# Pair weights by one broadcast row instead of 31 loads, a reload of x in column pieces, and 8 staging slots, in a two-layer recommender kernel on one core

**Trace summary.** The page is one execution under the profiler, slowest core; times in us unless marked ns, Lnnn a source line. Parts: engine busy times, 40 slices in busy tenths (PEclk is TensorE's granted clock), DMA queues, the critical chain, the costliest instruction groups (busy, mean ns, idle before and its releaser), DMA issues. The chain is left out here.

```text
span 498.4 us, 7278 instructions
## 1 busy us (share of the span) xinstructions
PE 485.6 (97%) x2328; PEld 407.2 (82%) x2328; DVE 347.4 (70%) x589; ACT 167.5 (34%) x291; POOL 154.9 (31%) x121
## 2 busy tenths in 40 slices
PE   8899699999999999999999999999999999999996
PEld 8899688888888888888887888888888888888883
DVE  3996489789957996689976944752685564642576
ACT  4542263424111311253233212422423472342321
POOL 3950199974444434477980000000000000000000
PEclk9999799999999999999999999999999999999999
DMA  9999443940292009622791075059004000000000
GB/s 229 325 222 236 133 128 99 224 100 1 53 236 51 0 18 251 151 75 74 171 245 28 2 212 126 0 113 221 3 6 163 16 1 1 0 0 0 1 1 2
DMA packets 30643, 48.81 MB, mean 98 GB/s; under 512 B 2928, under 2 KB 9108, under 8 KB 30616
## 3 DMA queue, kind: packets, MB, share of 16 engines
q1 hardware_dynamic: 17816, 27.50, 21.3%
q10 hardware_dynamic: 12800, 20.97, 18.8%
HBM read 48.46 MB, written 0.01 MB: 97 GB/s over the span
## 5 line engine op out<-in xcount | busy, mean ns | idle before, releaser
L488 PE MATMUL ps<-x_hl,w_hl 128*128 128x512 f32 (+1 forms) x576 | 213.3, 370 | 6.3 <-DVE x_hl L651 5.4
L490 PE MATMUL ps<-x_hl,w_hl 128*128 128x512 f32 (+1 forms) x576 | 212.4, 369 | 0.0
L489 PE MATMUL ps<-x_hl,w_hl 128*128 128x512 f32 (+1 forms) x576 | 211.6, 367 | 0.0
L488 PEld LDWEIGHTS ps<-x_hl,w_hl 128*128 128x128 f32 x576 | 109.7, 191 | 25.1 <-issue 5.1
L490 PEld LDWEIGHTS ps<-x_hl,w_hl 128*128 128x128 f32 x576 | 109.7, 191 | 18.2
L489 PEld LDWEIGHTS ps<-x_hl,w_hl 128*128 128x128 f32 x576 | 109.8, 191 | 18.1
L366 ACT CAST x_hl<-xT 128x512 fp32r<-128x512 f32 (+1 forms) x96 | 56.1, 585 | 155.3 <-PE ps L490 80.1
L651 DVE TENSOR_TENSOR x_hl<-xT,x_hl 128x512 fp32r<-128x512 f32 (+1 forms) x96 | 67.7, 706 | 50.2 <-ACT x_hl L366 49.3
L325 POOL TENSOR_TENSOR w_hl<-h,w_hl 128x512 fp32r<-128x512 f32 x48 | 69.9, 1466 | 37.7 <-ACT w_hl L360 35.4
L651 DVE TENSOR_TENSOR x_hl<-h,x_hl 128x512 fp32r<-128x512 f32 (+1 forms) x48 | 39.5, 827 | 27.5 <-ACT x_hl L366 26.4
L640 DVE STREAM_TRANSPOSE xT<-x_raw 128x512 f32<-128x512 f32 x80 | 52.8, 690 | 7.1 <-DMA x_raw<-in_r_x_dram 7.0
(11 more groups left out here) (91 smaller groups left out, 344.1 us busy)
## 6 DMA issues: line engine op xcount, KB each, us to landing
x_raw<-in_r_x_dram ACTq DMA_DIRECT2D x16, 1024.0 KB, 16.1
h<-in_L_rec_W_dram SPq DMA_DIRECT2D x48, 256.0 KB, 7.1
x_raw<-in_r_x_dram SPq DMA_DIRECT2D x8, 1024.0 KB, 10.1
x_raw<-in_r_x_dram ACTq DMA_DIRECT2D x4, 512.0 KB, 8.9
x_raw<-in_r_x_dram SPq DMA_DIRECT2D x4, 512.0 KB, 10.2
x_raw<-in_L_rec_W_dram SPq DMA_DIRECT2D x1, 2048.0 KB, 9.1
x_raw<-in_r_x_dram ACTq DMA_DIRECT2D x8, 128.0 KB, 7.1
x_raw<-in_r_x_dram SPq DMA_DIRECT2D x8, 128.0 KB, 8.8
```

The lines of the kernel that those rows point to most:

```text
L488: pe.matmul(acc, w_hi_ap, x_hi_ap, start=start, stop=False)
L489: pe.matmul(acc, w_hi_ap, x_lo_ap, start=False, stop=False)
L490: return pe.matmul(acc, w_lo_ap, x_hi_ap, start=False, stop=stop)
```

**Timings so far.**

| | before |
|---|---|
| median of 3 runs | 498.15 us (496.71 to 498.76) |
| profiled execution, its own time | 500.21 us |
| its span in the profile | 498.4 us |
| PE busy | 485.6 us, 97% |
| DVE busy | 347.4 us, 70% |
| ACT busy | 167.5 us, 34% |
| POOL busy | 154.9 us, 31% |
| DMA | 48.81 MB, mean 98 GB/s |

**Computes.**

```python
B, N_FEAT, D = (2048, 32, 64)
HID1, HID2, HOF = (1024, 512, 64)
gram = jnp.einsum('bnd,bmd->bnm', x, x)
pairs = gram[:, _IU, _JU]                 # the 496 pairs i < j
flat = x.reshape(x.shape[0], -1)          # 2048 x 2048
h = _batchnorm(jax.nn.relu(flat @ W1 + b1), g1, beta1)
h = _batchnorm(jax.nn.relu(h @ W2 + b2), g2, beta2)
hof = h @ W3 + b3
inter = jnp.concatenate([hof, pairs], axis=1)
return inter @ Wc + bc                    # Wc: 64 + 496 weights
```

**Change tried.** The 496 pair weights come in one load that puts the whole row on all 128 partitions (`wc_pairs`, in the place of `sum_in`). POOL, behind the low parts of the first half of W1, multiplies each row of the triangle by a mask column that is 1 on that row's four partitions (`row_is`) and writes the products into a 32 x 32 field that it has zeroed (`c_rows_of`); DVE adds that field up over the rows into `c_raw`, and the rest of `build_c` is as it was. The second half of tile 1's x is loaded in two column pieces: the left one once half of pass v = 1 is transposed, the right one when all of it is. Both later splittings of W1 (that of v = 2, which takes the first half of the outputs anew in the usual order of rows, and that of v = 5, which takes the second half) use 8 staging slots, where the one of v = 5 had 4. On SP, two loads of W1 stand ahead of the third part of x instead of behind it, and SP takes over two of ACT's four quarters in two later reloads of x.

```diff
@@ -48,7 +48,7 @@
 M2 = H2 // P
 XT_SLOTS = 8
 HL_SLOTS = 4
-W_STAGE = 4
+W_STAGE = 8
 PROD = 2
 BLKS = NT // 32
 HB = NT // 2
@@ -57,9 +57,12 @@
 V_END = V_B + TILES
 LAG = HL_SLOTS
 WARM_UP = 22
-WC_EARLY = 20
+NC = NF * (NF - 1) // 2
 C_AT = KT - 6
-X_PART2_AT = 6
+X_PART2_AT = 8
+X_HALF1_AT = 6
+LEFT_AT = 5
+LEFT, RIGHT = slice(0, NT // 2), slice(NT // 2, NT)
 PARTS = ((0, 4), (4, 8), (8, KT))
 PART_OF = [i for i, (lo, hi) in enumerate(PARTS) for _ in range(lo, hi)]
 TURNED_EARLY = KT // 2
@@ -74,6 +77,9 @@
 
         def sem(name):
             return ctx.enter_context(nc.semaphore(name))
+
+        def row(tiles):
+            return tiles.rearrange("p n c -> p (n c)")
 
 
         w_hl = sb("w_hl", [P, KT, 2, HALF], FP32R)
@@ -92,6 +98,9 @@
         c_full = setup[:, 0, P:2 * P].rearrange("p (j e) -> p j e", e=DK)
         ones = sb("ones", [P, P])
         c_raw = sb("c_raw", [P, NF])
+        row_is = sb("row_is", [P, NF])
+        wc_pairs = sum_in[:, 0, 0:NC]
+        c_rows_of = row(setup[:, 2:TILES, :]).rearrange("p (i j) -> p i j", j=NF)
         c_mask = sb("c_mask", [P, DK])
         c_hl = sb("c_hl", [P, 2, P], FP32R)
         NPAR = 3 * K2 + 3 * M2
@@ -141,10 +150,12 @@
 
         x_part = [[sem(f"x_part{h}{i}") for i in range(len(PARTS))] for h in range(2)]
         x_first = sem("x_first")
+        x_left = sem("x_left")
         x_loaded = sem("x_loaded")
         w_loaded = [sem(f"w_loaded{k}") for k in range(KT)]
         w2_loaded = sem("w2_loaded")
         c_loaded = sem("c_loaded")
+        c_rows = sem("c_rows")
         par_loaded = sem("par_loaded")
         l3_loaded = sem("l3_loaded")
         y_stored = sem("y_stored")
@@ -194,7 +205,6 @@
         w1_v = W1.rearrange("(i t e) n -> t i e n", t=KT, e=DK)
         VE = [K2 // 2, K2 // 2]
         W_FROM = (0, 2, V_B)
-        W_STAGES = (KT, 2 * W_STAGE, W_STAGE)
         AT_W2 = list(range(TURNED_EARLY + 1, KT, 2))
 
         def turned_slot(many, k):
@@ -207,7 +217,7 @@
 
             if w == 0:
                 return h1[:, k // TILES, k % TILES, :]
-            return h1[:, K2 - 2 if w == 2 or k % W_STAGES[w] >= W_STAGE else K2 - 1, k % W_STAGE, :]
+            return h1[:, K2 - 1 - k % W_STAGE // TILES, k % TILES, :]
 
         def w1_rows(w, k):
 
@@ -225,34 +235,26 @@
                               x_v[0, :, HALVES[half], P * lo + q * wide:P * lo + (q + 1) * wide]
                               ).then_inc(x_part[half][part], 16)
 
-        def load_x(eng, n, quarters, done, groups=slice(0, BLKS)):
+        def load_x(eng, n, quarters, done, groups=slice(0, BLKS), cols=slice(0, NT)):
 
             for q in quarters:
-                eng.dma_start(x_raw[32 * q:32 * q + 32, groups, :],
-                              x_v[n, :, groups, q * NT:(q + 1) * NT]).then_inc(done, 16)
+                eng.dma_start(x_raw[32 * q:32 * q + 32, groups, cols],
+                              x_v[n, :, groups, q * NT + cols.start:q * NT + cols.stop]).then_inc(done, 16)
 
         def reload_x(eng, v, n, quarters, done=x_loaded, groups=slice(0, BLKS)):
             eng.wait_ge(turned, v * KT)
             load_x(eng, n, quarters, done, groups)
 
-        def row(tiles):
-            return tiles.rearrange("p n c -> p (n c)")
-
         block = ctx.enter_context(nc.Block())
 
         @block.sync
         def _(sp):
             def load_w1(w, k):
-                if w and k >= W_STAGES[w]:
-
-                    sp.wait_ge(w_hi, w * KT + k - W_STAGES[w] + 1)
-                    sp.wait_ge(w_lo, w * KT + k - W_STAGES[w] + 1)
+                if w and k >= W_STAGE:
+
+                    sp.wait_ge(w_hi, w * KT + k - W_STAGE + 1)
+                    sp.wait_ge(w_lo, w * KT + k - W_STAGE + 1)
                 sp.dma_start(w_stage(w, k), w1_rows(w, k)).then_inc(w_loaded[k], 16)
-
-            def load_wc(i):
-                at = HO + i * (2 * NF - i - 1) // 2
-                src = Wc[at:at + NF - 1 - i, :].rearrange("a o -> o a").to_broadcast([DK, NF - 1 - i])
-                sp.dma_start(c_raw[DK * i:DK * i + DK, i + 1:NF], src).then_inc(c_loaded, 16)
 
             load_w1(0, 0)
             load_part(sp, 0, 0, (0, 1))
@@ -272,26 +274,26 @@
                 sp.dma_start(par_rows[3 * K2 + i * M2:3 * K2 + (i + 1) * M2, :],
                              v.rearrange("(m p) -> m p", p=P)).then_inc(par_loaded, 16)
 
-            sp.wait_ge(pool_set, 1)
-            for i in range(WC_EARLY):
-                load_wc(i)
+            sp.dma_start(wc_pairs, Wc[HO:HO + NC, :].rearrange("a o -> o a").to_broadcast([P, NC])).then_inc(c_loaded, 16)
             reload_x(sp, 1, 1, (0, 1), x_first, HALVES[0])
-            for k in range(W_STAGE):
+            for k in range(TILES):
                 load_w1(1, k)
-            for i in range(WC_EARLY, NF - 1):
-                load_wc(i)
-            reload_x(sp, 2, 1, (0, 1), x_loaded, HALVES[1])
+            sp.wait_ge(turned, KT + KT // 2)
+            load_x(sp, 1, (0, 1), x_left, HALVES[1], LEFT)
+            sp.wait_ge(turned, 2 * KT)
+            load_x(sp, 1, (0, 1), x_loaded, HALVES[1], RIGHT)
 
             sp.wait_ge(c_split, 2)
-            for k in range(W_STAGE, KT):
+            for k in range(TILES, KT):
                 load_w1(1, k)
+            reload_x(sp, TILES - 1, TILES - 2, (0, 1))
             reload_x(sp, TILES, TILES - 1, (0, 1))
             reload_x(sp, V_B, 0, (0, 1))
             sp.wait_ge(w_hi, 2 * KT)
             sp.wait_ge(w_lo, 2 * KT)
             for k in range(KT):
                 load_w1(2, k)
-            with sp.Fori(2, TILES) as n:
+            with sp.Fori(1, TILES) as n:
                 reload_x(sp, n + V_B, n, (0, 1))
 
             sp.wait_ge(turned, V_END * KT)
@@ -308,13 +310,30 @@
 
         @block.gpsimd
         def _(pool):
-            pool.memset(c_raw[:, :], 0.0).then_inc(pool_set, 1)
             pool.memset(ones[:, :], 1.0).then_inc(pool_set, 1)
             pool.memset(ident, 0.0).then_inc(pool_set, 1)
             pool.memset(eps_c[:, :], EPS).then_inc(pool_set, 1)
-            pool.wait_ge(pool_set, 4)
+            pool.wait_ge(pool_set, 2)
             pool.affine_select(out=ident, in_=ident, compare_op=ALU.not_equal, fill=1.0, base=0,
                                pattern=[[-1, P]], channel_multiplier=1).then_inc(pool_set, 1)
+
+            pool.affine_select(out=row_is[:, :], in_=ones[:, 0:NF], compare_op=ALU.is_ge, fill=0.0, base=0,
+                               pattern=[[-DK, NF]], channel_multiplier=1).then_inc(pool_set, 1)
+            pool.wait_ge(pool_set, 5)
+            pool.affine_select(out=row_is[:, :], in_=row_is[:, :], compare_op=ALU.is_ge, fill=0.0, base=DK - 1,
+                               pattern=[[DK, NF]], channel_multiplier=-1).then_inc(pool_set, 1)
+            pool.memset(row(setup[:, 2:TILES, :]), 0.0).then_inc(pool_set, 1)
+
+            def fill_c():
+
+                pool.wait_ge(pool_set, 7)
+                pool.wait_ge(c_loaded, 16)
+                at = 0
+                for i in range(NF - 1):
+                    n = NF - 1 - i
+                    pool.tensor_scalar(c_rows_of[:, i, i + 1:NF], wc_pairs[:, at:at + n], row_is[:, i:i + 1], None,
+                                       ALU.mult).then_inc(c_rows, 1)
+                    at += n
 
             def lo_of_w1(w, k):
 
@@ -334,6 +353,7 @@
 
             for k in range(KT):
                 lo_of_w1(0, k)
+            fill_c()
             for k in range(KT):
                 lo_of_w1(1, k)
                 x_plus_lo(2, k)
@@ -350,7 +370,7 @@
             load_part(act, 0, 0, (2, 3))
             load_part(act, 0, 1, (2, 3))
 
-            act.wait_ge(pool_set, 2)
+            act.wait_ge(pool_set, 1)
             act.copy(warm[:, :], ones[:, 0:1])
 
             def hi_of_w1(w, k):
@@ -422,14 +442,18 @@
                 hi_of_w1(0, k)
                 if k == 1:
                     load_part(act, 0, 2, (2, 3))
-                if X_PART2_AT <= k < X_PART2_AT + len(PARTS):
-                    load_part(act, 1, k - X_PART2_AT, (2, 3))
+                if X_HALF1_AT <= k < X_HALF1_AT + len(PARTS):
+                    load_part(act, 1, k - X_HALF1_AT, (2, 3))
                 hi_of_x(0, k, True, slice(0, HB), first=True)
             reload_x(act, 1, 1, (2, 3), x_first, HALVES[0])
             for k in range(KT):
                 hi_of_x(1, k, True, slice(HB, NT))
+                if k == LEFT_AT:
+                    act.wait_ge(turned, KT + KT // 2)
+                    load_x(act, 1, (2, 3), x_left, HALVES[1], LEFT)
                 if k == KT // 2:
-                    reload_x(act, 2, 1, (2, 3), x_loaded, HALVES[1])
+                    act.wait_ge(turned, 2 * KT)
+                    load_x(act, 1, (2, 3), x_loaded, HALVES[1], RIGHT)
                 if k == KT - 2:
                     act.wait_ge(c_built, 2)
                     act.copy(c_hl[:, 0, :], c_full[:, :, :].rearrange("p j e -> p (j e)")).then_inc(c_split, 1)
@@ -441,7 +465,7 @@
```

(16 more changed lines are left out.)

**Estimate beforehand.** TensorE was taken as the limit everywhere but in one gap before tile 1; of 7.4 us lost there, 2.9 would remain, a gain of about 4.5 us, giving 493.7 us, range 490.8 to 496.5.

**Effect.** Change in run time: -0.79%.

| | before | after |
|---|---|---|
| median | 497.77 us of 5 runs (496.71 to 498.76) | 493.63 us of 5 runs (492.98 to 494.68) |
| profiled execution, its own time | 500.21 us | 493.63 us |
| its span | 498.4 us | 491.9 us |
| pass v = 1 begins on PE | 34.47 us | 35.20 us |
| first transpose of tile 1's x on DVE | 56.29 us | 52.45 us |

The ratio of the two is 0.9921, with a 95% interval of 0.9899 to 0.9942: the kernel is faster by 4.1 us. All of it is won before tile 1 begins; behind that point the two profiles agree within 0.3 us. The profiled execution of before was 2.4 us longer than the median of its runs, so the two profiles differ by more (6.5 us) than the medians do.

The account below looks back on a forecast made before the run.

Parts of the forecast that it names:

- The wait for the weights would go: DVE before tile 1: one load, issued early, replaces its 7.63 us wait, until 46.05 us, for the 31 weight loads.
- POOL's 31 operations done before DVE asked at 46 us: POOL has 27.2 us free before tile 1, so 31 small operations should fit before DVE asks.
- where 1 to 2 had been allowed: DVE's new reduction over the spread weights: perhaps 1 to 2 us, ahead of need.
- Tile 1's x would land at 54.5 to 55.5 us: Before step 14: x lands not much earlier than DVE's wait until 56.29 us, leaving TensorE 1 to 2 us idle.
- about 1 us around the pair matrix: TensorE before tile 1: about 1 us more stays lost around C, beside the idle time before step 14.
- the bytes are the same and the queues were busy: Transfers of tile 1's x: the ground given for expecting x not much earlier, although its left piece starts sooner.
- 4.5 us of 7.4: TensorE before tile 1: of 7.4 us lost, 4.3 idle and 3.1 slow, all but 2.9 is won.
- No gain from the 8 staging slots: Later parts of the kernel: they only shift, TensorE hardly waits there, and the 8 stages should be worth nothing.
- The strongest way to lose: Before tile 1: smaller pieces and 128-fold row delay x by 5 us or more; about 501 us; slower given 0.06.

**Why the forecast held, and which steps of it did not.**

**The main cause.** The 31 small loads of pair weights made TensorE run dry, and replacing them by one load ended that. In the profile of the kernel before, DVE stood for 7.6 us in front of them with the low parts of five steps behind that wait; TensorE was idle for 4.27 us and then granted a clock of 0.51 and 0.64 in the two stretches from 54 to 62 us. The pass over the second half of the first tile, in which this falls, lost 7.5 us against its 16 steps at full pace; with the change it lost 0.5 us and the clock stayed at 1.00. With the row of weights and its spreading by POOL alone, that pass lost 2.5 us, tile 1 began at 59.68 us instead of 65.04, and the kernel took 494.85 us against 496.73 (ratio 0.996, 95% interval 0.9934 to 0.9985): 1.9 us of the 3.1 to 4.1 us that the whole change won. With the column pieces alone or with the rest alone it was no faster (ratios 1.0014 and 1.0029); what each of them adds beside the row was not run. Nor was it enough to end DVE's wait for weights: with all 31 loads issued early, and with the one row but SP's transfers held back, DVE waited for no weight, x of tile 1 came late, and the kernels took 497.66 us against 496.73 and 496.17 us against 496.35. The gain hangs on x as well as on the weights.

**The wait for the weights would go: right.** DVE's wait fell from 7.6 to 0.5 us. It was close, though. The forecast had POOL's 31 operations done before DVE asked at 46 us; they ended at 47.13 us, because the row let POOL begin at 35.81 us only and each product took 0.37 us. DVE then needed 2.04 us for the sum, where 1 to 2 had been allowed. The low part of step 11 was ready at about 50.3 us (49.90 plus a third of 1.09), and TensorE was to come to that step at 35.20 + 11 x 1.44 = 51.0 us: less than 1 us to spare.

**Tile 1's x would land at 54.5 to 55.5 us, and this, with about 1 us around the pair matrix, would leave 2.9 us lost: wrong.** This is the step that failed. It rested on "the bytes are the same and the queues were busy". They were busy, but slowly so: from 32 to 36 us of the kernel before, ACT's two quarters of x alone took the transfer engines to 84% and moved 203 GB/s, where with the row of weights alone both queues' quarters together moved 318 GB/s at 102%. With all 31 loads early, ACT's quarters alone took 95% and moved 201 GB/s. A full share of busy engines is no rate. x came at 52.45 us, and what stayed lost in that pass was 0.5 us, and 59.64 - 35.24 - 23.04 = 1.4 us in a second profiled execution of the changed kernel. The loads were what had held x back: with all 31 of them issued early, so that DVE waited for no weight, x came at 57.08 us, TensorE still ran dry for 3.03 us, and the kernel took 497.66 us, no better than before; with the one row in their place, and nothing else changed, x came at 53.37 us. The pieces of W1 that stand ahead of it in SP's queue had landed by 42.7 us with the row, and by 52.1 us with the loads early. Holding SP's issue back by 6.6 us without any small load brought x to 54.84 us and the time to 496.17 us. So for x the late issue is worth 0.6 to 1.5 us of the 3.2 to 3.7 us between them, and the loads themselves the rest; how, is open. In time the late issue took back the whole gain of the row (496.35 us for the kernel before on that chip), so the shares of the time are open too.

**What the forecast did not see.** TensorE now waits 1.3 us (1.5 us in the second profile) for the parameter rows between the two passes over the first tile. Two loads of W1 that stand sooner in SP's queue were tried with the staging slots and without the row, and the second pass began 0.9 us earlier; in the whole change it begins 0.7 us later than before, at 35.20 us. Neither shift is large beside the 1.5 us by which the start of that pass differed between two kernels that are alike up to there (34.47 us before, 35.99 us with the column pieces alone), but the wait stands in both profiles of the whole change and in no other. What delays the parameters was not tried.

**Why the number was right all the same.** 493.7 us was forecast and 493.63 measured, and that it fits so well is luck: errors offset each other. The sum took 4.5 us of 7.4 for won, leaving 2.9 us, near the top of its own 2 to 3 us (1 to 2 us idle, about 1 us around the pair matrix); between the two profiles 7.0 us were won in that pass, 0.7 us were given back ahead of it, and tile 1 began 6.3 us sooner. But the profiled execution of before, 500.21 us, was a long one: its median is 497.77 us, so a usual execution had some 2.4 us less to lose. The forecast subtracted a gain read from a long execution from a median. As the profiles of all kernels here take 432.2 to 433.5 us from the start of tile 1 on, a median execution of before should begin tile 1 near 63 us in the first runs and near 62 us in the two later sets, not at 65.04 us (an estimate from the medians 497.77, 496.73 and 496.35 us, with 1.8 us between a time and its span). Before took from 493.6 to 501.3 us on all the chips that it ran on, the whole change from 492.6 to 494.9 us. That the length of the gap makes this spread fits the granted clock (a mean of 0.989 in the longest of those executions, 0.998 in the shortest), but is not shown, as no short execution of before was profiled. The gain by medians is 4.1 us where the two were first compared and 3.1 us in later runs (493.23 against 496.35 us).

**No gain from the 8 staging slots: right.** Without the row, the slots, the order of W1 and the shifted reloads together gave a ratio of 1.0029; behind the start of tile 1 the profiles of before and after take 433.4 and 433.1 us.

**The strongest way to lose did not come.** The 128-fold row and the smaller pieces did not delay x: in the windows from 44 to 52 us the pieces were 1 KB packets and ran at 270 and 209 GB/s, and x was there sooner. The pieces without the row brought no gain; beside it the pieces and the rest together may add 1 to 2 us (gains of 4.1 and 3.1 us against 1.9), which the intervals do not settle.

**What to carry to other kernels.**

When the last of many small loads ends a wait, look at what stands behind them in the same queue before deciding where to put them: moving the loads forward only moved the wait from the weights to x, and one load in their place cured both. A share of transfer engines near 1 does not mean that the bytes cannot come sooner; read the GB/s beside it, and which transfers were under way together. And before a gain is read from one profile, set that execution's own time against the median: in a long execution there is more to lose than in a usual one.

**What the runs showed of the hardware.**

- Two quarters of x (32 partitions each, 2 KB packets) in one queue alone took 84 to 96% of the engines' time at 201 to 222 GB/s in three kernels; with the other queue's quarters beside them the engines moved 318 to 353 GB/s at 102 to 107%. The Trainium skill ("DMA: Bandwidth & Descriptors", "Issuing engines are not separate DMA queues") says that issuing from several engines at once saves only the sequencer's time; these runs do not settle whether that holds here, as the two queues' quarters also lie on other partitions, and SP's queue alone moved 383 GB/s with pieces of W1 (128 partitions). Two quarters of different queues put into one queue were not tried, nor whether the partitions or the places read in HBM matter.
- The stretch of 4 us in which a gap in TensorE's work ended had a granted clock of 0.58 for a gap of 3.03 us, of 0.69 for 3.25 us, of 0.51 for 4.27 us and of 0.50 for 5.50 us; gaps of at most 1.6 us left it at 1.00. (1.00 is the level of 2.4 GHz, 0.50 that of 1.2 GHz; the figures are means of a stretch.)
- POOL's products of 1 to 31 columns took 0.37 us each on average (0.29 to 0.63 us), hardly by their size: 31 of them 11.32 us. DVE's sum over 1,024 values for each partition, read at a step of 32, took 2.04 us, 2.0 ns a value.
